# Normalisation on ScalarE, a staged residual, and a last stage that copies the projection to SBUF

## Chip, core and metric

One core of one Trainium2 chip runs the kernel. The metric is the device time in microseconds of one launch.

## What is computed

One block of a network in float32: x is 4 x 1024 tokens of 256 channels. Layer normalisation of each row feeds an attention (16 heads of 16 channels, a clipped relative time bias, softmax over 1024 keys) and a mixture of 8 experts of width 704, two per token. Both results are added to x.

```python
def _layernorm(x, axis=-1, eps=1e-05):
    m = jnp.mean(x, axis=axis, keepdims=True)
    v = jnp.var(x, axis=axis, keepdims=True)
    return (x - m) / jnp.sqrt(v + eps)
...
        Q = (x @ Wq.T + bq).reshape(Bb, Tt, H, hd).transpose(0, 2, 1, 3)
...
        scores = scores + jax.nn.sigmoid(et_gate) * tp + is_gate
        attn = jax.nn.softmax(scores, axis=-1)
        context = jnp.matmul(attn, V)
...
        return context @ Wo.T + bo
...
    x = x + _L0_attn_ref(xn, ...) + _L0_ffn_ref(xn, ...)
```

## The kernel before

Every product in float32 is made of three products of float32r parts: a value is split into a high part (ScalarE's rounding copy) and a low part (VectorE's subtraction), and high*high, low*high and high*low are added in PSUM. Each stage is a block with one hand-written instruction stream per engine; semaphores order them, and a barrier stands between blocks. Each engine goes through its stream in order, so a wait holds everything written behind it.

**Projection** (`phase_project`, 0 to 153 us). 4096 tokens in 8 chunks of 512. Per chunk c: SP loads x into one of two places of `xbuf`; VectorE takes the statistics (L334, L343 to L351); ScalarE the square root (L288), VectorE the reciprocal (`invert`, L356); GpSimd subtracts the mean and multiplies, four instructions of 256 columns (`normalise`, L215), into `xn`. TensorE transposes (`x_T`, L427), ScalarE and VectorE split the transposed rows (L292, L360), and TensorE makes four column blocks of queries and keys (L441) and four row blocks of values and router logits (L453). ScalarE takes the high part of a column block with its bias (L306), VectorE the low part (L366), SP stores both (L171; five places in `parts`); VectorE copies the values (L374), and ScalarE then the logits (L297). TensorE's order is column blocks 0 and 1 of chunk c, transposes of chunk c+1, column blocks 2 and 3, row blocks. SP loads chunk c+3 once chunk c+1 is normalised. GpSimd has the tables of the time bias in the same stream: its order is memset of v_head, normalise 0, bias chain (L231 to L240), normalise 1, the spread of the tables, normalise 2, the first fixed rows (L477, L478), memset of v_tail, then normalise 3 to 7 with the other fixed rows behind 4. The values of chunks 4 to 7 go to v_tail.

**Routing and attention** (`phase_route`, `phase_attention`, to 982 us). TensorE, VectorE and ScalarE go through 16 units of four heads. GpSimd meanwhile clears and fills the rows that the experts read, splits the experts' weights, and at its end copies x to `sum_dram` in one DMA from DRAM to DRAM (L772).

**Experts** (`phase_experts`, to 1496 us). 71 tiles of 128 rows. For each, ScalarE scales the result into `ys` (L1197), which waits for the scatter before it (`y_stored`), and GpSimd adds it to `sum_dram` by an indirect DMA (L1097), one after another.

**Last stage** (`Combine`, at the end of the same block). 32 tiles of 128 tokens. SP loads Wo, the attention's context (four groups of 1 MB, `cin`), the bias bo and, when the last scatter has landed, the sums, eight loads of 512 KB. TensorE transposes the context (L1318) and multiplies by Wo (L1328) into one of four banks; ScalarE and VectorE split in between (L1348, L1355). GpSimd adds bo to the sums, two tiles at a time (L1308). VectorE adds the bank pair to the sums into `res` (L1368), and only that frees the banks (`res_ready` in `product`); SP stores two tiles at a time (L1298).

## Time and profile before

| | us |
|---|---|
| runs | 1554.04, 1554.92, 1549.27 (median 1554.04) |
| profiled execution | 1554.42 |
| its span | 1552.5 |
| busy: TensorE, VectorE, ScalarE, GpSimd | 1384.9, 1093.6, 881.5, 473.5 |

```profile
PE   1787359999999999899999999689999999999967
DVE  3454889998899899899999980156666665665635
ACT  2233007776677677677777778345565555565532
POOL 7742215777654224400000000112222122122215
PEclk8788559999999999999999999899999999999989
DMA  3574452644436765523333100676565565565685
```

Each digit is the busy share of one fortieth of the span (38.8 us) in tenths; PEclk is the clock that TensorE was granted, in tenths of full speed; DMA is the mean busy share of the 16 DMA engines. Columns 1 to 4 are the projection, up to 25 routing and attention, then the experts, and the last one and a half hold the last stage.

### The profile page before, as it was taken

The numbers are of one execution on the slowest core, as the hardware profiler recorded it, in microseconds if no ns is written. First come the engines' busy times: TensorE is split into PE (matmuls) and PEld (weight loads), VectorE is DVE, ScalarE is ACT, GpSimd is POOL, SyncE is SP. The second block draws the span as 40 slices with busy tenths as digits, with TensorE's granted clock in tenths as the row PEclk, the third lists the DMA queues.
The fourth block names the chain that finished last, engine by engine and source line by source line (L and its number), as shares of the span: only waits on it lengthen the run. The fifth ranks groups of instructions, "written<-read, shape, count | busy, mean of one in ns | idle before, by whom it ended". The sixth has DMA issues, their size and how long they took to land. (4 is left out here: it accounts for less than half of the span.)

```text
span 1552.5 us, 34013 instructions
## 1 busy us (share of the span) xinstructions
PE 1384.9 (89%) x12848; PEld 931.6 (60%) x12848; DVE 1093.6 (70%) x2581; ACT 881.5 (57%) x1252; POOL 473.5 (30%) x399
## 2 busy tenths in 40 slices
PE   1787359999999999899999999689999999999967
PEld 1666124444344344344444443489999999999967
DVE  3454889998899899899999980156666665665635
ACT  2233007776677677677777778345565555565532
POOL 7742215777654224400000000112222122122215
PEclk8788559999999999999999999899999999999989
DMA  3574452644436765523333100676565565565685
GB/s 110 176 203 176 95 168 74 94 98 104 92 80 172 195 195 135 156 54 49 48 49 42 14 9 12 249 226 153 149 162 152 150 162 151 150 163 149 152 215 188
DMA packets 201824, 200.68 MB, mean 129 GB/s; under 512 B 83823, under 2 KB 174625, under 8 KB 200515
## 3 DMA queue, kind: packets, MB, share of 16 engines
q1 hardware_dynamic: 175010, 131.53, 35.2%
q0 software_dynamic: 26656, 66.99, 14.8%
q8 instruction: 107, 1.75, 0.6%
q14 instruction: 51, 0.41, 0.1%
HBM read 133.89 MB, written 68.77 MB: 131 GB/s over the span
## 5 line engine op out<-in xcount | busy, mean ns | idle before, releaser
L938 ACT ACTIVATE probs<-sc 128x1024 f32<-128x1024 f32 x512 | 522.9, 1025 | 217.0 <-PE sc L854 159.7
L971 DVE CUSTOM_DVE_ANT_0 biased<-sm,bias_qk 128x512 bf16<-128x512 f32 x576 | 374.6, 689 | 44.9 <-PE sm L811 37.8
L1121 PE MATMUL gu<-w_all,x_hi 128*128 x1136 | 291.1, 329 | 1.8 <-DVE x_lo L1224 1.1
L811 PE MATMUL sm<-stack 62*128 62x512 f32 x1024 | 236.2, 457 | 39.2 <-DVE rowmax L974 18.8
L838 PE MATMUL sc<-stack 64*128 64x512 f32 x1024 | 259.1, 502 | 12.8 <-DMA stack<-maxT 12.8
L974 DVE TENSOR_REDUCE rowmax<-sm 128x1 f32<-128x512 f32 x384 | 247.5, 686 | 10.2 <-PE sm L811 4.1
L1097 POOL DMA_INDIRECT sum_dram<-ys,row_of x71 | 110.1, 1551 | 400.7 <-ACT ys L1197 400.7
L838 PEld LDWEIGHTS sc<-stack 64*128 64x128 f32 x1024 | 96.4, 185 | 221.7 <-issue 189.3
L1121 PEld LDWEIGHTS gu<-w_all,x_hi 128*128 128x128 f32 x1136 | 201.0, 189 | 2.8 <-issue 2.7
L1237 DVE TENSOR_TENSOR h_lo<-ht,h_hi 128x384 fp32r<-128x384 f32 x142 | 72.6, 553 | 158.7 <-ACT h_hi L1190 158.7
L1121 PE MATMUL gu<-w_all,x_lo 128*128 x568 | 183.5, 323 | 0.0
L870 PE MATMUL pv<-probs,v_tail 128*32 128x256 f32 x2048 | 163.8, 387 | 5.7 <-ACT ctxu L930 3.3
L870 PE MATMUL pv<-probs,v_head 128*32 128x256 f32 x2048 | 165.2, 389 | 2.7 <-ACT ctxu L930 1.7
L811 PEld LDWEIGHTS sm<-stack 62*128 62x128 f32 x1024 | 101.3, 194 | 95.9 <-DVE rowmax L974 40.6
L1230 DVE TENSOR_TENSOR wd_lo<-wd_raw,wd_hi 128x768 fp32r<-128x768 f32 x142 | 136.1, 959 | 29.6 <-ACT wd_hi L1174 14.6
L1144 PE MATMUL yp<-wd_hi,h_hi 128*128 128x256 f32 x426 | 128.8, 302 | 2.6 <-DVE h_lo L1237 2.6
L1174 ACT ACTIVATE wd_hi<-wd_raw 128x768 fp32r<-128x768 f32 x142 | 119.7, 843 | 11.6 <-DMA wd_raw<-w_dn_in 11.6
L1144 PE MATMUL yp<-wd_lo,h_hi 128*128 128x256 f32 x426 | 122.8, 288 | 0.0
L1144 PE MATMUL yp<-wd_hi,h_lo 128*128 128x256 f32 x426 | 122.7, 288 | 0.0
L1090 POOL DMA_DIRECT2D w_all<-w_split x4 | 5.4, 1361 | 335.5 <-POOLq L668 335.5
L1121 PEld LDWEIGHTS gu<-w_all,x_lo 128*128 128x128 f32 x568 | 107.5, 189 | 0.0
L1182 ACT ACTIVATE hid<-gu 128x352 f32<-128x352 f32 x142 | 66.0, 465 | 69.9 <-PE gu L1121 69.9
(171 smaller groups left out, 1934.3 us busy)
## 6 DMA issues: line engine op xcount, KB each, us to landing
wd_raw<-w_dn_in SPq DMA_DIRECT2D x142, 384.0 KB, 3.8
stack<-qk_dram SPq DMA_DIRECT2D x192, 128.0 KB
qk_dram<-w_gu SPq DMA_DIRECT2D x32, 512.0 KB, 3.2
w_raw<-w_gu_in POOLq DMA_DIRECT2D x8, 1408.0 KB, 6.5
w_split<-w_all POOLq DMA_DIRECT2D x4, 2816.0 KB, 12.8
w_all<-w_split POOLq DMA_DIRECT2D x4, 2816.0 KB, 24.4
xs_dram<-w_gu POOLq DMA_DIRECT2D x18, 512.0 KB, 3.1
xs<-xs_dram SPq DMA_DIRECT2D x71, 128.0 KB, 3.1
```

Source lines behind the costliest of these rows:

```text
L811: nc.tensor.matmul(sm[:, slot, :], stacks[buf][rows, 0, hp, P * j:P * j + P], stacks[buf][rows, 1, hp, HALF * half:HALF * half + HALF], st ...
L838: last = nc.tensor.matmul(sc[:, 2 * hp + s, :], stacks[buf][rows, 1, hp, P * i:P * i + P], stacks[buf][rows, 0, hp, HALF * half:HALF * hal ...
L870: last = nc.tensor.matmul(pv[32 * h:32 * h + 32, cols], v[:, at:at + 32], probs[:, step % 2, h, cols], start=(i == 0 and part == 0), stop= ...
L938: nc.scalar.activation(probs[:, step % 2, 2 * hp:2 * hp + 2, :], sc[:, 2 * hp:2 * hp + 2, :], ACT.Exp, scale=1.0 / SCALE_INV).then_inc(sem ...
L971: nc.vector.tensor_tensor_reduce(biased[:, slot], sm[:, slot, :], table, 1.0, LOWEST, ALU.add, ALU.max, to).then_inc(sem["ring_free"], 1)
L974: nc.vector.tensor_reduce(to, sm[:, slot, :], AX.X, ALU.max).then_inc(sem["ring_free"], 1)
L1097: pool.indirect_dma_start(mem["sum_dram"], bass.IndirectOffsetOnAxis(ap=mem["row_of"][:, t, 0:1], axis=0), ys[:], None, compute_op=ALU.add ...
L1121: last = nc.tensor.matmul(gu[:, 2 * j + which, 0:IC], x[:, k, :], w_all[:, bass.ds(e * (2 * GK) + at, IC)], start=(i == 0), stop=(i == 3 * ...
L1144: last = nc.tensor.matmul(yp[:, 0:D], h[:, NI // 2 * part + i, :], w, start=(n == 0), stop=(n == 3 * NI - 1))
L1174: nc.scalar.activation(wd_hi[:, NI // 2 * part:NI // 2 * part + NI // 2], wd_raw[:, q % WSLOTS], ACT.Copy)\
L1230: nc.vector.tensor_tensor(wd_lo[:, q % WSLOTS], wd_raw[:, q % WSLOTS], wd_hi[:, NI // 2 * part:NI // 2 * part + NI // 2], ALU.subtract)\
L1237: nc.vector.tensor_tensor(h_lo[:, 3 * part:3 * part + 3], ht[:, part, 0:3], h_hi[:, 3 * part:3 * part + 3], ALU.subtract)\
```

## The change

Five places, numbered as the prediction has them.

1. Start of the projection. The normalisation moves from GpSimd to ScalarE, as Identity with scale rstd and bias -mean*rstd (`nmr`, a new product of VectorE behind the reciprocal). VectorE instead of GpSimd sets v_head to one. SP loads chunk 1 before the weights of the values. ScalarE begins with the gates' exponential; weights have semaphores of their own, and chunk 0's column blocks wait for the first weights' low part alone.
2. Each chunk. ScalarE normalises chunk c+1 ahead of chunk c's copies; VectorE's reciprocal for chunk c+2 stands at the end of chunk c rather than that of c+1 at its start. GpSimd's stream keeps only the bias tables, the fixed rows and v_tail.
3. Residual. During attention GpSimd loads x in three parts into SBUF (the room of the raw weights, `w_raw`), adds bo, and stores them to `sum_dram`, ahead of the weight split; the copy of L772 goes.
4. `ys` has two places, so the copy of tile t waits for the scatter of t-2.
5. Last stage. ScalarE copies each pair of banks to `proj` (`take`), which frees the banks. The sums are added in SBUF, even pairs by VectorE, six pairs behind, odd pairs by GpSimd (`result`). bo and GpSimd's additions of it are gone. SP loads the last quarter of the context after half of the sums.

```diff
@@ -68,6 +68,8 @@
 PIECE = 256
+XPARTS = 3
+BEHIND = 6
...
@@ -142,6 +144,7 @@
         rstd = sb("rstd", [P, 2, 4], FP32)
+        nmr = sb("nmr", [P, 2, 4], FP32)
...
@@ -179,11 +182,11 @@
             sp.dma_start(mem["ident"][:], io["ident"]).then_inc(sem["ident_loaded"], 16)
-            sp.dma_start(wqk, io["w_qk"]).then_inc(sem["weights"], 16)
-            sp.dma_start(wvr, io["w_vr"]).then_inc(sem["weights"], 16)
+            sp.dma_start(wqk, io["w_qk"]).then_inc(sem["wqk_loaded"], 16)
+            load(1)
+            sp.dma_start(wvr, io["w_vr"]).then_inc(sem["wvr_loaded"], 16)
             sp.dma_start(bv[:], io["b_v"].partition_broadcast(P)).then_inc(sem["weights"], 16)
-            load(1)
...
@@ -208,22 +211,12 @@
         def _(pool):
-            def normalise(c):
-                s = c % 2
-                pool.wait_ge(sem["rstd_ready"], c + 1)
-                for a in range(4):
-                    last = nc.gpsimd.tensor_scalar(mem["xn"][:, c * 4 + a, :], xbuf[:, s, a], mean[:, s, a:a + 1],
-                                                   rstd[:, s, a:a + 1], ALU.subtract, ALU.mult)
-                last.then_inc(sem["xn_ready"], 1)
                                io["time_bias"][0:1, at:at + 1].partition_broadcast(2)).then_inc(sem["bias_loaded"], 16)
-            nc.gpsimd.memset(mem["v_head"][:], 1.0).then_inc(sem["ones_ready"], 1)
-            normalise(0)
...
@@ -238,7 +231,6 @@
             pool.dma_start(mem["bias_dram"].rearrange("c s e t -> s c e t"), bias_parts[:]).then_inc(sem["bias_stored"], 16)
-            normalise(1)
...
@@ -271,15 +263,11 @@
             link(nc.gpsimd.tensor_tensor(rise_pick[:, 2:3], rise_pick[:, 0:1], rise_pick[:, 1:2], ALU.add))
-            normalise(2)
             nc.gpsimd.memset(mem["v_tail"][:], 1.0).then_inc(sem["ones_ready"], 1)
-            for c in range(3, NC):
-                normalise(c)
-                if c == 4:
-                    fixed_rows(nc, mem, sem, 1)
+            fixed_rows(nc, mem, sem, 1)
...
@@ -287,6 +275,13 @@
+            def normalise(c):
+                act.wait_ge(sem["nmr_ready"], c + 1)
+                for a in range(4):
+                    last = nc.scalar.activation(mem["xn"][:, c * 4 + a, :], xbuf[:, c % 2, a], ACT.Identity,
+                                                bias=nmr[:, c % 2, a:a + 1], scale=rstd[:, c % 2, a:a + 1])
+                last.then_inc(sem["xn_ready"], 1)
...
@@ -298,6 +293,10 @@
             def chunk(c):
+                if c + 1 < NC:
+                    normalise(c + 1)
+                if c == 0:
+                    act.wait_ge(sem["weights"], 32)
...
@@ -312,14 +311,16 @@
-            root(0)
-            act.wait_ge(sem["weights"], 64)
-            nc.scalar.activation(wqk_hi[:], wqk, ACT.Copy).then_inc(sem["w_hi"], 1)
-            nc.scalar.activation(wvr_hi[:], wvr, ACT.Copy).then_inc(sem["w_hi"], 1)
-            x_hi(0)
             nc.scalar.activation(sig[:, 0:1], gates[:, 0:1], ACT.Exp, scale=-1.0).then_inc(sem["sig_ready"], 1)
+            root(0)
+            normalise(0)
+            act.wait_ge(sem["wqk_loaded"], 16)
+            nc.scalar.activation(wqk_hi[:], wqk, ACT.Copy).then_inc(sem["w_hi"], 1)
             root(1)
+            x_hi(0)
+            act.wait_ge(sem["wvr_loaded"], 16)
+            nc.scalar.activation(wvr_hi[:], wvr, ACT.Copy).then_inc(sem["w_hi"], 1)
...
@@ -353,7 +354,12 @@
                 dve.wait_ge(sem["std_ready"], c + 1)
+                if c >= 2:
+                    dve.wait_ge(sem["xn_ready"], c - 1)
                 nc.vector.reciprocal(rstd[:, c % 2], std[:, c % 2]).then_inc(sem["rstd_ready"], 1)
+                dve.wait_ge(sem["rstd_ready"], c + 1)
+                nc.vector.scalar_tensor_tensor(out=nmr[:, c % 2], in0=mean[:, c % 2], scalar=-1.0, in1=rstd[:, c % 2],
+                                               op0=ALU.mult, op1=ALU.mult).then_inc(sem["nmr_ready"], 1)
...
@@ -377,8 +383,6 @@
             def chunk(c):
-                if c + 1 < NC:
-                    invert(c + 1)
...
@@ -392,16 +396,21 @@
                     values(c, a)
+                if c + 2 < NC:
+                    invert(c + 2)
+            nc.vector.memset(mem["v_head"][:], 1.0).then_inc(sem["ones_ready"], 1)
             invert(0)
-            dve.wait_ge(sem["w_hi"], 2)
-            nc.vector.tensor_tensor(wqk_lo[:], wqk, wqk_hi[:], ALU.subtract).then_inc(sem["w_lo"], 1)
-            nc.vector.tensor_tensor(wvr_lo[:], wvr, wvr_hi[:], ALU.subtract).then_inc(sem["w_lo"], 1)
-            x_lo(0)
             statistics(1)
+            dve.wait_ge(sem["w_hi"], 1)
+            nc.vector.tensor_tensor(wqk_lo[:], wqk, wqk_hi[:], ALU.subtract).then_inc(sem["w_lo"], 1)
+            invert(1)
+            x_lo(0)
+            dve.wait_ge(sem["w_hi"], 2)
+            nc.vector.tensor_tensor(wvr_lo[:], wvr, wvr_hi[:], ALU.subtract).then_inc(sem["w_lo"], 1)
...
@@ -444,6 +453,8 @@
                         x_T(c + 1)
+                if c == 0:
+                    pe.wait_ge(sem["w_lo"], 2)
...
@@ -456,7 +467,7 @@
             x_T(0)
-            pe.wait_ge(sem["w_lo"], 2)
+            pe.wait_ge(sem["w_lo"], 1)
...
@@ -753,6 +764,23 @@
+            rows = lambda dram: dram[0:NTOK].rearrange("(n p) d -> p n d", p=P)
+            bo = mem["w_raw"][XPARTS][:, 0:D]
+            pool.dma_start(bo, io["b_o"].partition_broadcast(P)).then_inc(sem["bo_loaded"], 16)
+            for i in range(XPARTS):
+                part = slice(i * NT // XPARTS, (i + 1) * NT // XPARTS)
+                n = part.stop - part.start
+                x = mem["w_raw"][i][:, 0:n * D].rearrange("p (n d) -> p n d", n=n)
+                pool.dma_start(x, rows(io["x"])[:, part]).then_inc(sem["x_staged"], 16)
+                pool.wait_ge(sem["x_staged"], 16 * i + 16)
+                if i == 0:
+                    pool.wait_ge(sem["bo_loaded"], 16)
+                nc.gpsimd.tensor_tensor(x, x, bo.unsqueeze(1).to_broadcast([P, n, D]), ALU.add)\
+                    .then_inc(sem["bo_added"], 1)
+                pool.wait_ge(sem["bo_added"], i + 1)
+                pool.dma_start(rows(mem["sum_dram"])[:, part], x).then_inc(sem["sums_set"], 16)
+            pool.wait_ge(sem["sums_set"], 16 + 16 * XPARTS)
...
@@ -768,10 +796,8 @@
                     pool.wait_ge(sem["w_stored"], 16 * (slot + 1))
-            rows = lambda dram: dram[0:NTOK].rearrange("(n p) d -> p n d", p=P)
-            pool.dma_start(rows(mem["sum_dram"]), rows(io["x"])).then_inc(sem["sums_set"], 16)
             pool.wait_ge(sem["w_late"], 16)
-            pool.wait_ge(sem["sums_set"], 32)
+            pool.wait_ge(sem["sums_set"], 16 + 16 * XPARTS)
...
@@ -1048,7 +1074,7 @@
         h_lo = sb("h_lo", [P, NI, P], FP32R)
-        ys = sb("ys", [P, D], FP32)
+        ys = sb("ys", [P, 2, D], FP32)
...
@@ -1095,7 +1121,7 @@
                 pool.indirect_dma_start(mem["sum_dram"], bass.IndirectOffsetOnAxis(
-                    ap=mem["row_of"][:, t, 0:1], axis=0), ys[:], None, compute_op=ALU.add).then_inc(sem["y_stored"], 16)
+                    ap=mem["row_of"][:, t, 0:1], axis=0), ys[:, t % 2], None, compute_op=ALU.add).then_inc(sem["y_stored"], 16)
...
@@ -1192,9 +1218,9 @@
-                if t:
-                    act.wait_ge(sem["y_stored"], 16 * t)
-                nc.scalar.activation(ys[:], yp[:, 0:D], ACT.Copy, scale=mem["row_of"][:, t, 1:2].bitcast(FP32))\
+                if t > 1:
+                    act.wait_ge(sem["y_stored"], 16 * (t - 1))
+                nc.scalar.activation(ys[:, t % 2], yp[:, 0:D], ACT.Copy, scale=mem["row_of"][:, t, 1:2].bitcast(FP32))\
...
@@ -1281,32 +1307,43 @@
         sem, t = self.sem, self.t
-        sp.wait_ge(sem["gate_up"], 2 * NTILE)
-        sp.dma_start(t["wo"][:], self.io["w_o"]).then_inc(sem["wo_loaded"], 16)
-        for g in range(GU):
+        def context(g):
                     sp.dma_start(t["cin"][64 * b:64 * b + 64, g, s], self.ctx_rows[g, b, s]).then_inc(sem["in_loaded"][g], 16)
-            if g == 0:
-                sp.dma_start(t["bo"][:], self.io["b_o"].partition_broadcast(P)).then_inc(sem["bo_loaded"], 16)
-        sp.wait_ge(sem["y_stored"], 16 * NTILE)
-        for q in range(NT // 4):
+        def sums(q):
                 .then_inc(sem["sums_loaded"][q], 16)
+        sp.wait_ge(sem["gate_up"], 2 * NTILE)
+        sp.dma_start(t["wo"][:], self.io["w_o"]).then_inc(sem["wo_loaded"], 16)
+        for g in range(GU - 1):
+            context(g)
+        sp.wait_ge(sem["y_stored"], 16 * NTILE)
+        for q in range(NT // 8):
+            sums(q)
+        context(GU - 1)
+        for q in range(NT // 8, NT // 4):
+            sums(q)
         for j in range(NT // 2):
-            sp.wait_ge(sem["res_ready"], j + 1)
-            sp.dma_start(self.out_rows[:, 2 * j:2 * j + 2, :], t["res"][:, 2 * j:2 * j + 2, :])\
+            sp.wait_ge(sem["res_odd" if j % 2 else "res_even"], j // 2 + 1)
+            sp.dma_start(self.out_rows[:, 2 * j:2 * j + 2, :], t["proj"][:, 2 * j:2 * j + 2, :])\
+    def result(self, engine, j):
+        pair = slice(2 * j, 2 * j + 2)
+        engine.wait_ge(self.sem["proj_taken"], j + 1)
+        engine.wait_ge(self.sem["sums_loaded"][j // 2], 16)
+        engine.tensor_tensor(self.t["proj"][:, pair, :], self.t["proj"][:, pair, :], self.t["sums"][:, pair, :], ALU.add)\
+            .then_inc(self.sem["res_odd" if j % 2 else "res_even"], 1)
     def pool(self, pool):
-        sem, t = self.sem, self.t
-        pool.wait_ge(sem["bo_loaded"], 16)
-        for j in range(NT // 2):
-            pool.wait_ge(sem["sums_loaded"][j // 2], 16)
-            pair = t["sums"][:, 2 * j:2 * j + 2, :]
-            self.nc.gpsimd.tensor_tensor(pair, pair, t["bo"][:].unsqueeze(1).to_broadcast([P, 2, D]), ALU.add)\
-                .then_inc(sem["bo_added"], 1)
+        for j in range(1, NT // 2, 2):
+            self.result(pool, j)
...
@@ -1320,7 +1357,7 @@
             if n >= 4:
-                pe.wait_ge(sem["res_ready"], (n - 4) // 2 + 1)
+                pe.wait_ge(sem["proj_taken"], (n - 4) // 2 + 1)
...
@@ -1341,11 +1378,20 @@
         nc.scalar.activation(t["wo_hi"][:], t["wo"][:], ACT.Copy).then_inc(sem["wo_split"], 1)
+        def take(j):
+            act.wait_ge(sem["proj_done"], 2 * j + 2)
+            nc.scalar.activation(t["proj"][:, 2 * j:2 * j + 2, :], self.op[:, 2 * j % 4:2 * j % 4 + 2, 0:D], ACT.Copy)\
+                .then_inc(sem["proj_taken"], 1)
             nc.scalar.activation(t["chi"][:, n % 2], self.ct[:, n % 2], ACT.Copy).then_inc(sem["chi_ready"], 1)
+            if n % 2 and n > 1:
+                take(n // 2 - 1)
+        take(NT // 2 - 1)
...
@@ -1362,21 +1408,21 @@
                 split(n)
-            pair = slice(2 * j, 2 * j + 2)
-            dve.wait_ge(sem["bo_added"], j + 1)
-            dve.wait_ge(sem["proj_done"], 2 * j + 2)
-            nc.vector.tensor_tensor(t["res"][:, pair, :], t["sums"][:, pair, :],
-                                    self.op[:, 2 * j % 4:2 * j % 4 + 2, 0:D], ALU.add).then_inc(sem["res_ready"], 1)
+            if j >= BEHIND and j % 2 == 0:
+                self.result(dve, j - BEHIND)
+        for j in range(NT // 2 - BEHIND, NT // 2, 2):
+            self.result(dve, j)
...
@@ -1417,7 +1463,7 @@
                 ("wo", [P, KT, D], FP32), ("wo_hi", [P, KT, D], FP32R), ("wo_lo", [P, KT, D], FP32R),
-                ("bo", [P, D], FP32), ("cin", [P, GU, 2, HU, D], FP32), ("sums", [P, NT, D], FP32), ("res", [P, NT, D], FP32),
+                ("cin", [P, GU, 2, HU, D], FP32), ("sums", [P, NT, D], FP32), ("proj", [P, NT, D], FP32),
```

## Rows read from the trace of the kernel before

**Rows 1.** Windows: busy PE, PEld, DVE, ACT, POOL; clock; DMA share; GB/s.

```profile
88.60:92.70 4.10, 4.00 (x15) 3.43 (x16) 1.38 (x2) 1.02 (x1) 4.10 (x4) 0.58 0.46 157
...
100.00:120.00 20.00, 14.40 (x66) 11.60 (x66) 10.37 (x26) 5.51 (x12) 8.45 (x8) 0.83 0.98 237
...
660.00:900.00 240.00, 234.38 (x2793) 102.82 (x2793) 222.92 (x569) 173.40 (x182) 0.00 (x0) 0.99 0.30 42
...
1100.00:1300.00 200.00, 200.00 (x1457) 199.45 (x1456) 123.29 (x205) 116.89 (x234) 44.86 (x29) 1.00 0.60 154
...
1515.00:1552.50 37.50, 30.43 (x220) 27.58 (x220) 20.43 (x44) 9.99 (x26) 18.74 (x16) 0.94 0.51 181
```

**Rows 2.** Waits, 0 to 150 us: total us, times, longest.

```profile
PE tr L427 <- POOL w_gu L215: 49.6, 8, 15.2
```

**Rows 3.** Timeline of the start: start us, length us, instruction, idle before.

```profile
4.61 1.41 DVE L334 BATCH_NORM_STATS2 stats<-w_gu 128x6 f32<-128x256 f32 x4 [4.61 <-DMA w_gu<-x_in]
...
8.68 6.37 POOL L215 TENSOR_SCALAR w_gu<-w_gu,mean,rstd 128x256 f32<-128x256 f32 x4 [0.81 <-DVE rstd L356]
...
18.21 1.28 ACT L321 ACT_TABLE_LOAD   x1
...
19.60 1.19 PE L441 MATMUL qk<-stack,wqk_hi 128*128 128x512 f32 x2 [2.46 <-DVE stack L360]
...
34.03 4.82 POOL L215 TENSOR_SCALAR w_gu<-w_gu,mean,rstd 128x256 f32<-128x256 f32 x4
...
38.91 1.97 PE L427 MATMUL tr<-ident,w_gu 128*128 128x128 f32 x8 [14.11 <-POOL w_gu L215]
...
49.01 0.42 DVE L374 TENSOR_TENSOR v_head<-vr,bv 128x256 f32<-128x256 f32 x1 [0.56 <-PE vr L453]
```

**Rows 4.** Timeline of later chunks of the projection, VectorE and TensorE.

```profile
77.37 0.16 DVE L343 TENSOR_TENSOR both_stats<-stats 128x8 f32<-128x8 f32 x1
...
88.70 1.53 PE L427 MATMUL tr<-ident,w_gu 128*128 128x128 f32 x8 [2.78 <-POOL w_gu L215]
...
92.46 1.01 DVE L343 TENSOR_TENSOR both_stats<-stats 128x8 f32<-128x8 f32 x1
...
142.61 0.42 DVE L374 TENSOR_TENSOR v_tail<-vr,bv 128x256 f32<-128x256 f32 x1 [0.56 <-PE vr L453]
...
151.52 0.42 DVE L374 TENSOR_TENSOR v_tail<-vr,bv 128x256 f32<-128x256 f32 x1 [0.58 <-PE vr L453]
```

**Rows 5.** Lines by form, 0 to 153 us: busy us, mean ns, idle.

```profile
L306 ACT ACTIVATE w_gu<-qk,bqk 128x512 fp32r<-128x512 f32 x32 | 22.0, 687 | 31.2 <-PE qk L441 31.2
...
L360 DVE TENSOR_TENSOR stack<-tr,stack 128x1024 fp32r<-128x1024 f32 x8 | 9.8, 1225 | 45.5 <-ACT stack L292 45.5
```

**Rows 6.** Two lines by themselves: ns min/median/max, first and last start.

```profile
L1197 ACT ACTIVATE ys<-yp,row_of x71: 473/473/476, 1006.7 to 1496.4; 128x256 f32<-128x256 f32 x71
...
L1348 ACT ACTIVATE chi<-ht x32: 383/384/386, 1497.9 to 1547.2; 128x256 fp32r<-128x256 f32 x32
```

**Rows 7.** Timeline of the last stage, TensorE and VectorE.

```profile
1497.45 0.44 PE L1318 MATMUL ht<-ident,cin 128*128 128x128 f32 x2 [1.55 <-DMA cin<-ctx_dram]
...
1503.50 0.39 PE L1328 MATMUL gu<-wo_hi,chi 128*128 128x256 f32 x1
...
1545.97 0.35 PE L1328 MATMUL gu<-wo_hi,chi 128*128 128x256 f32 x1
...
1548.23 0.35 PE L1328 MATMUL gu<-wo_hi,chi 128*128 128x256 f32 x1 [0.36 <-DVE clo L1355]
...
1549.28 0.69 DVE L1368 TENSOR_TENSOR res<-sums,gu 128x512 f32<-128x512 f32 x1 [0.60 <-PE gu L1328]
```

**Rows 8.** DMA issues: count, KB each, us from issue to landing.

```profile
gates<-is_gate_in POOLq DMA_DIRECT2D x1, 0.0 KB, 4.2
```

**Rows 9.** Waits of 232 to 982 us, attention.

```profile
PEld sc L838 <- DMA stack<-maxT: 17.5, 10, 4.5
```

**Rows 10.** The page's part 5: busy us, mean ns, idle before.

```profile
L1090 POOL DMA_DIRECT2D w_all<-w_split x4 | 5.4, 1361 | 335.5 <-POOLq L668 335.5
```

4 lines of the change are left out of this document (2 added, 2 removed).

## Prediction

> **What bounds the kernel now.** I read the views in the order of the stages, since the 70 to 89% busy shares are means over stages with different limits. First the windows. In the expert tiles and most of attention TensorE is full (200 of 200 us at clock 1.00, and 234.38 of 240 in a quiet stretch of attention at 0.99 [rows 1]), and nothing that the change touches there is on its path. That leaves the two ends. In the projection (the first 153 us) the waits view says who ends TensorE's idle time: the transposes of the normalised rows waited 49.6 us for GpSimd's L215, eight times [rows 2]. The timeline shows how. GpSimd needs 4.8 us for the four rows of one chunk, and before chunk 1 it first walks through the bias tables: the normalisation of chunk 1 starts at 34.03, though TensorE has been idle since 24.8 (38.91 less the 14.11 its row gives) [rows 3]. In a later chunk TensorE stands 2.78 us before the transposes, and the granted clock of the next 4 us is 0.58, between 1.2 and 2.4 GHz [rows 1, 4]. One chunk takes 15.6 us from value copy to value copy (49.01 to 142.61, six chunks), while the last one, which has nothing to normalise, takes 8.9 (142.61 to 151.52) [rows 3, 4]. In the last stage the output projection starts at 1497.45, does the four tiles that its four banks hold, the last from 1503.50, and must wait for the sums to land and VectorE to free a bank. At the pace of 2.26 us a pair (1545.97 to 1548.23) the other 28 products would take 31.6 us; the last starts 44.7 us after the fourth, so the hole is 13.1 us. The end comes 2.5 us after VectorE's last sum (1549.28 plus 0.69) [rows 7].
>
> **Part 1, the start.** New order: VectorE sets v_head to one first. 4368 columns at the 1.05 ns a column that its longest rows show (1.225 us for 1024, less 0.15 [rows 5]) are 4.6 us, from about 0.7, so the first statistics start at 5.3 and not 4.61 [rows 3]. Bounds 0 and 0.7 us later; I take 0.7. ScalarE does the exponential first: it waits for the gates, whose second load lands 4.2 us after its issue [rows 8] (near 2, the second in GpSimd's queue), so 6.2; 0.2 for it, then the table for the square root, 1.28 us [rows 3], ready at 7.75, just behind the variance (7.5). Root, reciprocal, the new product -mean*rstd (0.2) and the hand-overs: 8.4. Four ScalarE passes replace GpSimd's 6.37 us [rows 3]. A pass of 256 columns takes 0.38 us without a pointer operand and 0.47 with one [rows 6]; with two, 0.57, and back to back about 2.1 us for four. That shape is not in the trace: bounds 1.5 (four times 0.38) and 4.8 (GpSimd's time), I take 2.1 as the rows are of the same engine. So transposes from 10.5; with their 1.97, the rounding copy of 1024 columns (about 1.0) and the subtraction (1.23 [rows 5]) the first product is at 15.0, not 19.60 [rows 3].
>
> The Trainium skill, "ScalarE: Activation LUTs", section "What ACT_TABLE_LOAD costs", puts a switch of the table set at 2.66 us, of which 1.28 is the load and the rest a drain. The load's row has the 1.28 us; of a drain no row here speaks. By the page's figure the square root and all behind it would be 1.4 us later.
>
> Two column blocks of six products, 512 columns each, last 5.2 us at the low clock (19.60 to 24.8; 0.43 us a product, so 0.217 at 2.4 GHz), so chunk 1's transposes can start at 20.2; its rows were normalised at 16 (ScalarE has them in hand after the weight copies). Before they started only after 34.03 + 4.82 [rows 3]. The bias work no longer has anyone waiting behind it: it starts at 16 and ends near 60 with the fixed rows and v_tail, whose reader is chunk 4. Chunk 0 then ends 10.1 us later (the same path before, from 38.9 to 49.01 [rows 3]) or, with the second half at the high clock, some 8: I take 28.5 against 49.0. **Gain 20.5.**
>
> **Part 2, a chunk in the steady state.** Count from the last value product of the chunk before. VectorE's value copy, reciprocal and product end at 0.85. ScalarE's four passes: 2.95. TensorE has its two column blocks by 2.6 (12 x 0.217) and goes into the transposes (1.53 [rows 4]) nearly without a gap. VectorE sets the pace, since it waits for ScalarE's first high part: 2.95 + 0.69 = 3.65. Then without a pause low part 0.7, statistics 1.4, low part 0.7, x_lo 1.2, the small chain of six steps 0.8 (0.16 each, a little overlapped), low part, values, low part, values (0.7, 0.4, 0.7, 0.4): 10.65 [rows 3, 4, 5, 7]. The third and fourth value products wait for the logits copies: 11.4. TensorE's own sum is 24 x 0.217 + 24 x 0.112 (264 columns) + 1.53 = 9.4, ScalarE's 2.1 + 4 x 0.69 + 1.0 + 0.9 = 6.8, both less. So 6 x 11.4 = 68.4 against 93.6. Two things go on top. While GpSimd writes the fixed rows, VectorE's tiny steps stretch: the 8-column sum takes 1.01 us, six times its usual time [rows 4]; two chunks lie beside that work now, and each has the small chain and the new product on VectorE's path: 4 us (bounds 0 and 6). And DMA: a chunk moves 2.6 MB; 11.4 us of it are 230 GB/s, and the window with the stack loads shows 237 GB/s at a share of 0.98 [rows 1]. The 1.5 MB of stacks cost 2.5 us (bounds 0 and 6.6, all of it exposed). **Gain 93.6 - 68.4 - 6.5 = 18.7.** Waits that are new: ScalarE waits for VectorE's product with the copies of the chunk queued behind; SP's loads wait for ScalarE now, earlier than for GpSimd. VectorE's reciprocal waits for chunk c-2's rows, long done. Chunk 7 normalises nothing: 8.9 as before.
>
> **Part 3, the residual and the bias bo.** GpSimd adds bo to x in three parts while attention runs: three loads and stores of 1.4 MB and three sums, 8192 columns in all. At its slowest pace here, 4.82 us for 1024 [rows 3], that is 39 us, and the transfers one after another at 237 GB/s are 36: at most 75 on an engine that later idles 335.5 us before the experts [rows 10]. Cost: nothing. What it can hurt is attention's small row loads: TensorE waited 17.5 us for them in ten places, up to 4.5 each [rows 9], when a large transfer ran. The 4 MB copy of before goes, 8 MB in pieces come: 0, bounds -5 and +5.
>
> **Part 4, ys with two buffers.** ScalarE's copy of the last tile no longer waits for the scatter of the one before: 0.5 us earlier, and VectorE's wo_lo with it. The first transposes wait for ctx at 1497.45 all the same [rows 7]. Nothing to 0.3.
>
> **Part 5, the last stage.** A ScalarE pass of 0.6 us a pair (512 columns) frees the banks, so the products no longer wait for the sums. The hole of 13.1 us goes. The pace stays 2.26 a pair: it is the loop product, transposes, high part, low part, product, and the new pass falls between two high parts with little to spare (bounds 0 and 0.6 a pair, all of the pass). Its 0.6 us is the 0.69 of 512 columns with a pointer operand [rows 5] less 0.09. Product 31 starts at 1503.5 + 14 x 2.26 = 1535.1 and not 1548.23 [rows 7]. VectorE's sums come six pairs behind; after the last low part (1535) it still has pairs 8, 10, 12 and 14, 0.69 each, to 1537.8, and GpSimd ends pair 15 at 1538.1; 2.5 us for the last store give 1540.7. But eight stores (2.1 MB) then leave in a burst from 1535.7: at 181/0.51 = 355 GB/s [rows 1] 5.9 us and a landing give 1542.5, at 237 GB/s 1546. ctx's last quarter is now loaded among the sums, 5.2 MB in all, 15 us at 355 GB/s; product 24 needs it at 1503.5 + 21 x 1.13 = 1527, so it is hidden if the loads begin before 1512. I take 1542.5. **Gain 10** (bounds 6 and 12).
>
> **Sum.** The profiled run took 1554.42 us with a span of 1552.5. 1552.5 - 20.5 - 18.7 - 10 = 1503.3, and 1.9 around it 1505.2; the median of the runs is 0.4 below the profiled one: **1504.8 us**.
>
> **Rivals.** (a) Ports in the last stage and the projection. With both inputs in SBUF, VectorE's sums and GpSimd's run at once, as they did not before (VectorE read a bank). In the trace VectorE's short SBUF operations stretch beside GpSimd's [rows 4], and GpSimd's first four normalising passes took 6.37 and not 4.82 us while VectorE subtracted weights [rows 3]. If a VectorE sum waits for a GpSimd one (1.2 us) and the low parts queue behind it, five sums cost 0.9 each and the end 3 more: 8 us, 1513. The Trainium skill, "GPSIMD Engine Reference", section "1. Specifications", says that the SBUF interfaces are shared and that VectorE instructions with two SBUF inputs contend: it speaks against this split. The same time comes if the 0.6 us pass lies in the loop: 14 x 0.6 = 8.4. 16%. (b) DMA sets the projection's pace or attention loses collisions: 6 to 7 us, 1511. 8%. (c) The move doesn't do what it says: VectorE's wait for the first high part and the small steps eat the shorter pass and a chunk stays at 15: only the start and the tail count, 1523. 7%. (d) TensorE stays at 1.2 GHz in the projection: 17.6 us a chunk, longer than now, so 12 lost and 30.5 gained, 1536. Against it, chunk 7 runs at the high clock with its 0.3 us gaps. 4%. (e) Better than summed (attention collisions vanish, burst hidden, pace 10.6): 1494. 5%. (f) The other side: attention's place behind a shorter, denser projection leaves TensorE at the low clock; a unit of some 46 us (16 of them from 232 to 975), which TensorE fills [rows 1], could take up to 92, so the gain of 49 is gone from about one unit on, and two make 1505 + 92 = 1597. Each stage of the trace is back at 1.00 within microseconds of full work, so 2%.
>
> **Chances and range.** Forecast 58%, (a) 16, (b) 8, (c) 7, (d) 4, (e) 5, (f) 2. Faster by over 0.5% (7.8 us, about what a measurement of this kernel can tell) holds for all but (f) and an unnamed rest of 2: 0.96, same 0.02, slower 0.02. The range takes in the bounds above and (a), (b), (c), (e): 1491 to 1526.
>
> **What would show it.** In the waits of the projection, TensorE's 49.6 us for normalised rows falls below 6; chunk 1's transposes start near 20, value copies are 11 to 12 us apart, and the stage ends near 114. GpSimd's normalising row is gone and a ScalarE row of 256 columns takes 0.57. In attention the units stay at 46 us. In the tail 32 products run without the 13.1 us hole, the last from 1535 less 39. The forecast is wrong where a chunk still takes over 14 us (then see VectorE's chain, or a clock near 0.5), where VectorE's sums in the tail take over 1 us, or where the expert tiles change at all.

## The result and the profile after

The changed kernel takes 1502.57 us (median of 4 runs, 1499.98 to 1506.23) against 1553.46 us (median of 4) for the kernel before: ratio 0.9678, 95% interval 0.9651 to 0.9706. Predicted were 1504.8 us, with a range of 1491 to 1526. The profiled run took 1502.22 us, its span is 1499.6 us, 52.9 less than before.

Four marks cut both traces into stages: GpSimd's first MEMSET of the next block (end of the projection), ScalarE's last copy of ctxu (end of attention), its last copy of ys (end of the experts), and the end of the span.

```
us            projection  attention  experts  last stage  span
before           153.4       822.1     520.9      56.1    1552.5
after            112.8       820.9     519.0      46.9    1499.6
difference       -40.6        -1.2      -1.9      -9.2     -52.9
```

The start, from the timeline of after (start us, length us, engine, line, operation, count, idle before it); it answers to [rows 3]:

```profile
6.60 1.28 ACT L276 ACT_TABLE_LOAD   x1
...
7.89 0.21 ACT L276 ACTIVATE std<-vareps 128x4 f32<-128x4 f32 x1
...
8.54 2.07 ACT L281 ACTIVATE w_gu<-w_gu,nmr,rstd 128x256 f32<-128x256 f32 x4 [0.44 <-DVE nmr L361]
```

The root starts 0.01 us after the 1.28 us of the table load, and ScalarE's four passes take 2.07 us where GpSimd's took 4.82 to 6.37. The waits of 0 to 120 us (who for whom: us, times, longest), which answer to [rows 2]:

```profile
DVE w_gu L372 <- ACT w_gu L305: 22.4, 10, 3.1
...
PE tr L436 <- ACT w_gu L281: 11.4, 5, 10.8
```

TensorE's wait for normalised rows fell from 49.6 to 11.4 us, and 10.8 of these are the very first; before a later chunk it is under 0.2 us. (The sign that the prediction names, below 6 us, had left out that first wait.) What is left is VectorE's wait for the first high part, which stands behind the four passes in ScalarE's queue: 2.72 us in nearly every chunk. The windows (start:end, length, busy us (instructions) of PE, PEld, DVE, ACT, POOL, TensorE's clock, DMA share, GB/s), beside [rows 1]:

```profile
28.00:32.00 4.00, 3.60 (x15) 3.42 (x16) 2.22 (x7) 0.85 (x6) 2.82 (x5) 0.59 0.66 209
32.00:44.00 12.00, 11.06 (x63) 9.36 (x62) 7.57 (x21) 7.17 (x16) 8.78 (x13) 1.00 0.76 243
44.00:56.00 12.00, 9.57 (x51) 8.32 (x50) 8.13 (x19) 5.48 (x12) 12.00 (x7) 0.86 0.76 272
56.00:67.00 11.00, 9.91 (x57) 8.15 (x57) 7.50 (x21) 6.44 (x14) 2.28 (x1) 1.00 0.54 184
67.00:78.00 11.00, 9.73 (x56) 7.96 (x55) 7.54 (x21) 6.30 (x14) 0.00 (x0) 1.00 1.06 198
78.00:90.00 12.00, 10.79 (x63) 8.95 (x63) 7.82 (x22) 6.57 (x15) 0.00 (x0) 1.00 1.01 370
```

In these windows the clock is whole but for two places. Each chunk's last value copy starts at 31.21, 42.48, 55.96, 67.19, 78.49, 89.73, 99.93 and 108.83 us: steps of 11.27, **13.48**, 11.23, 11.30, 11.24, 10.20 and 8.90. The step of 13.48 and the late 31.21 belong to the two places with a low clock. The timeline of after shows the cause, first VectorE and GpSimd at chunk 0:

```profile
22.52 1.77 POOL L230 TENSOR_TENSOR v_tail<-v_tail 2x900 f32<-2x900 f32 x1
22.80 1.51 DVE L344 TENSOR_TENSOR both_stats<-stats 128x8 f32<-128x8 f32 x1
...
25.35 1.77 POOL L232 TENSOR_TENSOR v_tail<-v_tail 2x900 bf16<-2x900 f32 x1
25.47 1.67 DVE L352 TENSOR_TENSOR vareps<-var,diff 128x4 f32<-128x4 f32 x1
...
46.91 3.75 POOL L269 MEMSET v_tail<- 128x4368 f32 x1
...
49.74 0.16 DVE L345 TENSOR_TENSOR diff<-stats 128x4 f32<-128x4 f32 x1
49.94 0.75 DVE L348 TENSOR_SCALAR mean<-both_stats 128x4 f32<-128x4 f32 x1
...
50.62 1.03 POOL L488 CAST stack<-w_gu 128x1024 fp32r<-128x1024 f32 x1
50.73 0.93 DVE L352 TENSOR_TENSOR vareps<-var,diff 128x4 f32<-128x4 f32 x1
```

Add start and length. The sum of 8 columns ends at 24.31 and GpSimd's subtraction at 24.29; vareps at 27.14 and 27.12; the mean at 50.69 and the memset at 50.66; chunk 2's vareps at 51.66 and the CAST behind the memset at 51.65. In these rows VectorE's small step does not run slower: it stands until GpSimd's instruction ends. (The last section has rows that end otherwise.) TensorE waits behind this chain, 3.65 us at chunk 0 and 2.26 at chunk 2, and the windows with a low clock begin there. The last stage of after, beside [rows 7]:

```profile
1491.57 2.49 DVE L1341 TENSOR_TENSOR proj<-proj,sums 128x512 f32<-128x512 f32 x4
1492.28 4.29 SPq L1332 DMA_DIRECT2D out<-proj  x8
1492.78 0.60 ACT L1384 ACTIVATE proj<-gu 128x512 f32<-128x512 f32 x1 [1.10 <-PE gu L1365]
1493.46 1.72 POOL L1341 TENSOR_TENSOR proj<-proj,sums 128x512 f32<-128x512 f32 x1 [2.66 <-ACT proj L1384]
```

Every pair takes 2.25 us. Behind the last product lie four of VectorE's sums, GpSimd's last one (1.72 us, its others 1.28) and eight stores: 6.8 us from ScalarE's last copy (1492.78) to the end.

### The profile page after: what moved, and what is told of

Its sections match the earlier page's. It is cut to its first block and busy times, and to the rows that moved or that the text cites. A ratio compares the mean times of both kernels' runs of the same rounds, so it can differ in the third digit from the quotient of the medians.

```text
span 1499.6 us, 34033 instructions
## 1 busy us (share of the span) xinstructions
PE 1366.8 (91%) x12848; PEld 918.6 (61%) x12848; DVE 1093.7 (73%) x2582; ACT 904.3 (60%) x1299; POOL 443.3 (30%) x367
## 5 line engine op out<-in xcount | busy, mean ns | idle before, releaser
L1223 ACT ACTIVATE ys<-yp,row_of 128x256 f32<-128x256 f32 x71 | 33.7, 475 | 121.0 <-PE yp L1170 121.0
## 6 DMA issues: line engine op xcount, KB each, us to landing
w_split<-w_all POOLq DMA_DIRECT2D x4, 2816.0 KB, 11.6
```

## Experiments

Each is compared with the kernel before on its own chip (1547.75 to 1550.08 us there). The stages come from each run's trace by the four marks:

```
us             projection  attention  experts  last stage  span
e1_proj           113.2       822.7     521.3      56.4    1513.6
e2_last           147.4       818.3     519.9      48.2    1533.8
e3_pool_norm      136.8       824.0     518.6      46.9    1526.3
e4_bias_late      109.8       824.6     518.5      48.4    1501.3
e5_pieces         113.8       825.7     519.0      47.6    1506.1
e6_early          108.8       821.9     518.9      49.4    1498.9
e7_catch          113.6       830.1     519.2      45.0    1507.9
e8_best           106.5       821.3     520.3      44.2    1492.3
e9_linked         108.9       821.4     518.8      48.2    1497.3
e10_best2         107.5       823.3     520.0      45.2    1496.0
e11_stacks        111.6       827.3     519.0      44.1    1502.0
e12_ys1           112.0       818.6     520.9      46.2    1497.7
```

Attention is spread over 818 to 830 us, though none of e3 to e12 changes a line of it against after (e11 only moves the load of its first stacks). So an edit is judged by its own stage, and by the whole time only where the effect is larger than that spread. Each stage stands on one trace. After, e1, e7 and e12 have the same code in the projection and end it at 112.8, 113.2, 113.6 and 112.0: differences of 1.6 us there are scatter.

**The parts alone.** e1 is the kernel before with the projection's part of the change only; e2 has all the rest and the old projection.

> The kernel before with only the projection's part of the change (order of the start, normalisation by ScalarE, GpSimd's queue without it). If the parts of the change are independent, the projection ends near 113 us instead of 153.4 and the time is 1553.5 - 40.6 = about 1513, attention and the experts as before. The rival, that the places interact (the last stage or attention gives some of it back, or part of the 40.6 us needs the staged residual), gives a time off by more than 2 us from 1513, and a different share of the 1.2 us that attention gained.

> The kernel before with everything but the projection's part: residual and bo staged in attention, two buffers for ys, the new last stage. If the parts are independent: 1553.5 - 9.2 (last stage) - 1.9 (experts) - 0 to 1.2 (attention) = 1541 to 1542.5, the projection at 153.4. If the last stage's gain was partly one of the projection's shift, the last stage is longer than 47.5 us here and the time above 1543.

e1: 1514.78 us (1511.99 to 1520.14), ratio 0.9773 (0.9733 to 0.9813), projection 113.2, last stage 56.4. e2: 1538.45 us (10 runs, 1533.84 to 1551.03), ratio 0.9939 (0.9910 to 0.9968), experts and last stage 519.9 and 48.2. The ratios multiply to 0.9713, the whole change has 0.9678: within the intervals the parts look independent. What parts 3 and 5 each bring of the last stage's gain, no run separates, as e2 has both. Against the kernel before on the same chip (1550.08 us, 13 runs from 1543.73 to 1555.53) e2 gains 11.6 us, as expected, and e1 35.3, less than 40.6. The projection of before would account for most of it: in the trace of e2, which has the same code there, it ended at 147.4 and not at 153.4. Chunk 4 has 2.8 of these 6.0 us. Its windows, first before, then e2:

```profile
98.00:102.00 4.00, 2.88 (x14) 2.04 (x12) 2.23 (x7) 1.55 (x3) 3.21 (x3) 1.00 1.04 242
102.00:106.00 4.00, 2.32 (x10) 2.23 (x11) 0.99 (x3) 0.31 (x1) 1.63 (x2) 0.61 1.06 140
106.00:110.00 4.00, 4.00 (x12) 3.08 (x11) 2.59 (x8) 1.40 (x2) 0.00 (x0) 0.54 1.03 136
```

```profile
96.80:100.00 3.20, 2.70 (x12) 1.88 (x10) 1.60 (x5) 1.33 (x3) 2.60 (x3) 1.00 1.06 243
100.00:104.00 4.00, 1.71 (x12) 1.58 (x13) 1.61 (x4) 0.80 (x2) 2.24 (x2) 1.00 1.07 134
104.00:108.00 4.00, 3.96 (x24) 3.36 (x23) 3.45 (x11) 2.10 (x5) 0.00 (x0) 1.00 1.06 133
```

Both traces have the same 2.80 us wait of TensorE for GpSimd in this chunk. The clock fell after it in one execution (15.66 us for the chunk) and did not in the other (12.89). Chunk 6 shows the same, 14.38 us with windows at 0.70 and 0.87 against 12.82 at 1.00. So GpSimd's slow normalisation cost its wait, and on top of it, in some chunks of some executions, 1.6 to 2.8 us of low clock. The change takes the wait away, and in the four traces with its projection the stage is scattered by 1.6 us only.

**Who normalises.** e3 keeps the change's order of the start and everything else, but GpSimd normalises: chunks 0 and 1 ahead of its bias work, 2 and 3 between its steps, the rest behind the memset. (The cut line stands for all of `normalise`.)

```
-    last = nc.scalar.activation(xn, xbuf, ACT.Identity, bias=nmr, scale=rstd)
+    last = nc.gpsimd.tensor_scalar(xn, xbuf, mean, rstd, ALU.subtract, ALU.mult)
```

> The changed kernel, its order of the start and all else kept, but GpSimd normalises the rows again (chunks 0 and 1 before its bias work, 2 and 3 between its steps). Theory: the shorter chunk comes from ScalarE's 2.1 us in place of GpSimd's 4.8 us: each of six chunks is 2.4 to 3 us longer again (13.9 to 14.5), and at the start GpSimd's 6.4 us cost another 3 to 5 us: 1519 to 1527, with TensorE waiting 2 to 3 us for the rows in every chunk. Rival: the order of the start and VectorE's earlier reciprocal give the shorter chunk, and who normalises matters little: the chunk stays at 11.3 to 12 and the time at 1503 to 1509.

1527.89 us (1520.84 to 1528.78), ratio 0.9841 (0.9801 to 0.9881). The projection ends 24.0 us later than in after. Chunk 2 takes 20.36 us, as chunk 3's rows wait behind GpSimd's tables, chunks 3 to 5 take 16.58, 14.62 and 14.32, and TensorE waits again:

```profile
PE tr L440 <- POOL w_gu L217: 36.8, 7, 13.7
```

The time is just above the 1519 to 1527 that I expected, and the rival falls. Of the 40.6 us of the projection about 24 are the engine that normalises, its slower passes together with their place between the tables, and about 17, by difference, the order of the start and the rest; no run separates these.

**GpSimd beside VectorE's small steps.** e4 holds GpSimd's bias work back; e5 cuts its long steps up; e9 does so with a wait after each piece of v_tail.

```
 e4:  pool.wait_ge(sem["sig_ready"], 3)
+     pool.wait_ge(sem["var_ready"], 3)
 e5, e9:
-     nc.gpsimd.memset(v_tail[:], 1.0)
+     for at in range(0, 4368, 546): nc.gpsimd.memset(v_tail[:, at:at + 546], 1.0)
-     two subtractions of the bias, each in link(...)
+     each in four parts, every part in link(...)
 e9:  v_tail's pieces too, each in link(...): its end is waited for before the next starts
```

> The changed kernel with one wait more: GpSimd's bias work starts only when VectorE has the variance of chunk 2 (about 24 us) and not at 16.1. Theory of contention between GpSimd and VectorE: the small steps of chunk 2's statistics (1.51, 0.88 and 1.67 us in the changed kernel) go back to 0.15 to 0.3 us each, chunk 0's last value copy comes 2.5 to 3.5 us earlier (31.2 to about 28.2), TensorE's wait before 28.4 and the low clock after it go; GpSimd's work meets a later chunk instead, so the net is 0 to 3 us faster: 1500 to 1502.5. Rival: the steps are slow for another reason that belongs to the start (the loads, a shared PSUM bank): they still take over 0.8 us each and the time stays within 1 us of 1502.6 or rises.

> The changed kernel with GpSimd's long steps cut up: v_tail is set to one in eight pieces of 546 columns (0.47 us each by 3.75 / 8) and the two subtractions of the bias split (1.77 us each) in four parts each (0.45 us). Theory: a small step of VectorE (two inputs in SBUF, or one number per row applied in SBUF) stands until the GpSimd instruction that is running ends, so its longest stay falls from 1.5 and 1.7 to at most 0.6 us each; chunk 0's last value copy comes 1.5 to 3 us earlier than 31.2 and chunk 2's step of 13.48 falls to 11.3 to 12.3: the projection ends 2 to 5 us earlier than 112.8, the time is 1498 to 1501. Rival: the two engines share a rate, or VectorE loses to every GpSimd instruction again and waits until the queue of them is through: the sum of the stretched steps stays at 3.5 us (chunk 0) and 2 us (chunk 2), and so does the time.

> The run with the pieces once more, with one difference: GpSimd waits for each piece of v_tail to end before it starts the next, as it did between the parts of the bias split. Theory: VectorE's step gets its turn only where GpSimd leaves a gap between two instructions; with gaps, the mean of chunk 4's statistics takes at most 0.8 us (one piece) and not 3.87, and chunk 2's step is 11.3 to 12.3 us instead of 16.70; the projection ends 4 to 5 us earlier than the 113.8 of that run, near 109, the time 1497 to 1501. Rival: a memset keeps VectorE out as long as any of them is left, gap or not: 3.5 us or more again, a step of about 16 us.

e4: 1501.54 us (1499.33 to 1503.47), projection 109.8. Chunk 0's last value copy came at 26.9 (31.2 in after), the small steps beside it took 0.15 to 0.17 us each, and the memset met the small steps beside chunk 3 instead of chunk 2, where the time from copy to copy rose to 14.58. Its timeline, VectorE and GpSimd:

```profile
55.92 3.74 POOL L270 MEMSET v_tail<- 128x4368 f32 x1
...
57.22 0.15 DVE L345 TENSOR_TENSOR both_stats<-stats 128x8 f32<-128x8 f32 x1
57.29 0.16 DVE L346 TENSOR_TENSOR diff<-stats 128x4 f32<-128x4 f32 x1
57.48 2.20 DVE L349 TENSOR_SCALAR mean<-both_stats 128x4 f32<-128x4 f32 x1
```

The mean ends at 59.68, the memset at 59.66: a wait to the end, moved with the instruction it waits for. The sums of two inputs ahead of the mean are not held up by a memset, though GpSimd's subtractions held one up in after.

e5: 1506.03 us (1501.41 to 1510.34), projection 113.8. I expected 1498 to 1501; half of the mechanism held. The pieces of the bias subtraction, each waited for, let VectorE in (sum of 8 columns 0.45 us, vareps 0.48; chunk 0 ends at 28.15). The pieces of the memset did not, and the step grew to 16.70 us:

```profile
46.81 4.01 POOL L275 MEMSET v_tail<- 128x546 f32 x8
...
46.98 3.87 DVE L355 TENSOR_SCALAR mean<-both_stats 128x4 f32<-128x4 f32 x1
```

Eight instructions back to back held VectorE up as one would: 46.98 + 3.87 = 50.85 is the end of the eighth (50.82). e9: 1500.55 us (1494.18 to 1504.68), projection 108.9:

```profile
46.99 4.22 POOL L275 MEMSET v_tail<- 128x546 f32 x7
...
48.24 0.55 DVE L355 TENSOR_SCALAR mean<-both_stats 128x4 f32<-128x4 f32 x1
```

With a gap after each piece the mean takes 0.55 us and chunk 2's step is 11.55. For these memsets what decides is whether GpSimd leaves a gap, not how long one instruction is. The Trainium skill, "SBUF — State Buffer", section "SBUF: two separate sides", puts it as an exclusive lock on a shared pair of ports, held for the whole instruction; the ends that coincide here agree with it, and so does its finer rule that a VectorE operation with two SBUF inputs is held up only by GpSimd operations that read SBUF, which a memset does not. A lock that ends with each instruction would have let the mean of e5 in after the first piece, about 0.5 us; it stood 3.87, so for instructions back to back the measurement differs, and it decides.

**VectorE's wait behind the normalisation.** e6 places reciprocal and product ahead of VectorE's last value copy, and the four passes ahead of ScalarE's last logits copy.

```
-    for a in range(1, 4): values(c, a)
-    invert(c + 2)
+    values(c, 1); values(c, 2); invert(c + 2); values(c, 3)
 ScalarE (chunk 1 is normalised at the start of chunk 0):
-    if c + 1 < NC: normalise(c + 1)
+    if a == 3 and c + 2 < NC: normalise(c + 2)
     logits(c, a)
```

> The changed kernel with the rows of the next chunk normalised earlier: VectorE's reciprocal and product stand ahead of its last value copy, and ScalarE's four passes ahead of its last logits copy. Theory: what sets a chunk's 11.3 us is VectorE's chain of work plus its 2.72 us wait for the first high part, which stands behind the normalisation; 1.2 to 1.5 us less of that wait in each of six chunks: 9.8 to 10.2 us a chunk, the projection ends 6 to 9 us earlier, the time 1494 to 1497. Rival: the third and fourth value products wait for logits copies that stand behind the passes, or TensorE's transposes come too soon for the buffer: the chunk stays within 0.4 us of 11.3 and the time at 1501 to 1504.

1500.20 us (1498.89 to 1503.93), ratio 0.9679 (0.9632 to 0.9726). The steady chunk fell from 11.3 to 10.3 to 10.5 us, not quite to 10.2; the projection ended at 108.8, 4.0 us earlier where I expected 6 to 9. The rest is chunk 2, whose small steps still met GpSimd: 14.12 us. The mechanism holds, its size was too large. The whole time can't show it: the ratio is that of after (0.9678), above the 1494 to 1497 us that I expected.

**The end.** In e7 VectorE begins six pairs behind, as in after, and then catches up.

```
-BEHIND = 6
+CATCH_UP = {6: (0,), 8: (2,), 9: (4,), 10: (6,), 11: (8,), 12: (10,), 14: (12,), 15: (14,)}
+   pair 15 is VectorE's too, GpSimd keeps 1, 3, ... 13
```

> The changed kernel with VectorE's sums of the last stage catching up: they begin six pairs behind as now but are only one behind from pair 12 on, and pair 15 is VectorE's too, so that after the last product one sum and one or two stores are left. Theory: the end is set by the backlog (four VectorE sums, GpSimd's 1.72 us sum, eight stores in a burst): the last sum ends at 1493.8 and not 1495.2 on the clock of the changed kernel, the end comes 2.0 to 3.5 us earlier: last stage 43.4 to 44.9 instead of 46.9. Rival: a store's own landing sets the end, whenever it is issued, or VectorE's extra sums delay low parts (0.68 us each beside 2.25 us a pair): the last stage stays at 46.5 to 48.

1503.31 us (1496.53 to 1509.69), ratio 0.9681 (0.9633 to 0.9729); the profiled execution is the one of 1509.69, with 830.1 in attention: the whole time cannot tell. Its own stage can: 45.0 us, and from ScalarE's last copy (1503.85) to the end of the span (1507.9) 4.05 us, in e8 4.04, in after and in e2, e4, e5 and e6 6.8. So 2.8 us of after's end were backlog. One sum is left behind the last copy, as in the timeline of e8_best:

```profile
1488.26 0.60 ACT L1396 ACTIVATE proj<-gu 128x512 f32<-128x512 f32 x1 [1.10 <-PE gu L1377]
1488.89 0.69 DVE L1353 TENSOR_TENSOR proj<-proj,sums 128x512 f32<-128x512 f32 x1 [0.56 <-ACT proj L1396]
```

**Together.** e8 is e5, e6 and e7 in one; e10 has e9's pieces in place of e5's; e11 is e10 with the stacks' loads after chunk 5.

> The three edits of the runs before together (GpSimd's steps in pieces, rows normalised earlier, VectorE's sums catching up). If they are independent, the gains add up: 2 to 5, 6 to 9 and 2 to 3.5 us, 1502.6 - 13 = about 1489 (1485 to 1493). If they share a cause (with the rows earlier, VectorE's small steps are no longer on the path), less than 9 us: above 1493.

> Rows normalised earlier, VectorE's sums catching up, GpSimd's pieces each waited for. Theory: a chunk of 10.3 us leaves the DMA no room (2.6 MB a chunk at the 237 to 240 GB/s of the full windows are 10.9 us), so of the 1.0 us a chunk that the earlier rows give about half comes back as waits for x and for the stored parts: the projection ends at 104 to 107, the time 1491 to 1496. Rival: DMA isn't in the way, and what lengthened chunks 3 and 5 (12.27 us) in the run before was GpSimd's memset: all chunks are 10.3, the projection ends at 101 to 103.5.

> As the run before, and SP loads the first stacks of attention (1.5 MB) after chunk 5's stores and not after chunk 3's. If DMA sets the pace of chunks 4 and 5, they fall from about 12.3 to 10.3 to 11 us and the projection ends 1 to 2.5 us earlier; attention begins after routing, later than the stacks land, and loses nothing: 1489 to 1495. Rival: the loads only collide later, with the last chunks or with routing's scatter, and the time is that of the run before within 1.5 us, or longer by up to 5 if attention's first unit waits.

e8: 1497.11 us (6 runs, 1494.26 to 1501.23), ratio 0.9659 (0.9623 to 0.9695). e10: **1495.50 us** (1491.03 to 1498.46), ratio 0.9643 (0.9621 to 0.9665). e11: 1496.65 us (1493.21 to 1503.81), 0.9647 (0.9623 to 0.9670). All three medians are below after's 1502.57, but each on another chip. By the ratios e10 gains 5 us on after (0.9678 and 0.9643, intervals that just meet; 7 by the medians), and e8 and e11 are not clear of it. That is less than the parts add up to. The steps of e8 say why: 10.31, 11.06, 12.27, 10.65, 12.27, 10.94, 8.90. Chunk 3 met GpSimd (a mean of 0.81 us, vareps 0.93) and no wait for DMA. Chunk 5 met new waits, in the timeline of e8:

```profile
75.60 0.69 ACT L311 ACTIVATE w_gu<-qk,bqk 128x512 fp32r<-128x512 f32 x1 [1.02 <-DMA qk_dram<-w_gu]
...
76.78 1.41 DVE L343 BATCH_NORM_STATS2 stats<-w_gu 128x6 f32<-128x256 f32 x4 [1.42 <-DMA w_gu<-x_in]
```

At 10.3 us a chunk the engines wait for DMA beside the stack loads. In e10 these waits add up to 3.9 us, all in chunk 5 (12.46); its first long chunks (11.94 and 12.62) have none, there VectorE's small steps met GpSimd's fixed rows (mean 0.95 and 0.98, vareps 0.90). e11 moved the collision instead of removing it:

```profile
ACT w_gu L311 <- DMA qk_dram<-w_gu: 6.4, 2, 4.9
```

Chunks 4 to 6 took 11.16, 10.32 and 9.79 us, and the last, which held this wait, 14.48 (8.90 in e10): the rival of that run held.

**ys in one buffer** (all else as after):

> The changed kernel with ys in one buffer again. Theory (the prediction's): ScalarE's copy of the last tile waits about 0.5 us for the scatter before it, the rest is hidden, so the time is that of the changed kernel, 1502.6, plus 0 to 0.5. Rival: the copies waited for scatters in many tiles, and the second buffer gave the 1.9 us by which the experts were shorter: the experts take 520.5 to 521 us instead of 519.0, the time 1504 to 1505.

1503.64 us (1499.58 to 1508.36), ratio 0.9712 (0.9684 to 0.9741). The experts took 520.9 us, as before (520.9) and in e1 (521.3), while the eleven traces with two buffers have 518.5 to 520.3. Which engine waited for the scatter, in before and in e12 (us, times):

```profile
  DMA sum_dram<-ys,row_of: 19.4, 7
```

```profile
  DMA sum_dram<-ys,row_of: 13.8, 4
```

In after this wait is gone from ScalarE. So the rival held: not only the last tile waited, and the second buffer is worth 1 to 2 us of the experts, by three traces with one buffer against eleven with two (the whole time, 1.1 us above after's on another chip, can't show it).

## Why the prediction came out as it did, point by point

- **Part 1, the start.** First product at 15.16 (15.0 predicted), chunk 1's transposes at 19.53 (20.2), four passes 2.07 us (2.1). Two terms were mis-sized. The memset of v_head took 3.70 us from 1.71, not 4.6 from 0.7. And chunk 0's last value copy came at 31.21, not 28.5: I costed chunk 0's second half as a clean path and put both stretched chains into part 2, though GpSimd's bias work, which I had starting at 16, lies beside chunk 0. Its steps stood some 3.5 us there, TensorE waited 3.65 us and ran 28 to 32 at clock 0.59. Gain 17.8, not 20.5; e4, with GpSimd silent there, ended chunk 0 at 26.9.
- **Part 2, the chunk.** Mechanism and pace were right: VectorE sets it, waits 2.72 us for the first high part (2.8 by my count, from 0.85 to 3.65), 11.23 to 11.30 us in a chunk that GpSimd leaves alone (11.4). Three terms were too dear: 2.5 us for the stack loads, which cost nothing at 11.3 us a chunk (windows 67 to 90: DMA share 1.06 and 1.01, steps 11.30 and 11.24); 4 us of stretching, of which one chain (2.2) fell into this part; and chunk 6, which has no statistics to make, at 10.20 instead of 11.4. Gain 24.9, not 18.7. The errors of parts 1 and 2 have opposite signs: 42.7 in sum against 39.2 forecast, to the last value copy of chunk 7. Of these, 2.1 us come back: the next stage, which waits for the last stores, starts 3.96 us behind that copy (108.83 to 112.79) and before 1.87 (151.52 to 153.39). This cost had no term in my sum. Why it differs stays open: in e6 and e8, whose projections are shorter still, it is 2.85 and 2.26.
- **The clock.** I took the 15.6 us of before as the kernel's. Chunk 4 took 12.89 us in e2 and 15.66 in before, as the clock holds or falls after the same wait, so the gain of the projection is itself 35 to 41 us by these two executions.
- **Part 3.** Nothing, as forecast: GpSimd's three loads, sums and stores end at 477 us, the engine idles long after. Attention's 1.2 us lie within its spread. The waits for small row loads, 17.4 us in after, 23.4 in e7 with 830.1 us of attention, 12.9 in e2 with 818.3 and 17.5 before, go the same way as the stage; that they cause all of it was not tested.
- **Part 4.** Mis-sized: 0 to 0.3 forecast, 1 to 2 us measured (e12). I looked at the last tile only; the wait of ScalarE for the scatter stood seven times in the trace of before.
- **Part 5.** The hole is gone, the pace 2.25 (2.26), the last product 39.1 us after the last copy of ys (1491.80 less 1452.74; 38.7 predicted), the end 7.8 us behind it (7.4): gain 9.2, not 10. e7 shows that 2.8 us of the end were the backlog, which I had named and counted as fixed.
- **Rival (a), ports.** In the last stage it did not decide: VectorE's sums kept 0.68 us, GpSimd gave way (1.72 for 1.28). In the projection the ports cost what is told above, inside the sum. **(b)** did not hold for this change; it became true at 10.3 us a chunk (e8, e10, e11). **(c)**, a chunk that stays at 15, holds only if GpSimd normalises (e3). **(d)** and **(f)**, a low clock that stays, did not appear. Neither did **(e)**: the chunk took 11.3 and not 10.6 us, and the burst of stores was not hidden.
- **The total.** The span fell by 52.9 us where 49.2 were forecast (20.5, 18.7 and 10). The errors are -2.7 (part 1), +6.2 (part 2), -2.1 (the wait behind the stage), -0.8 (part 5) and +3.1 (attention and experts). That they leave 3.7 us is in part luck.

## What to carry to other kernels

Where one engine's instruction can hold up another's, ask of each small step on the critical chain which instruction of the other may be running then, and give that engine gaps: a wait between its pieces freed VectorE (0.55 us), cutting alone did not (3.87 us). Work taken from a helper engine is worth its wait plus the low clock that the wait brings, and the second varies from run to run. And when a loop has been shortened, read the DMA share again: at 11.3 us a chunk a share of 1.0 cost nothing, at 10.3 it took part of the gain back.
